# A new order of the step on four engines, and one step for beginning, loop and end

## The chip, the cores and the metric

The kernel runs on one core of a Trainium2 chip. The time is that of the device in microseconds (us); less is better. A core has a matrix engine (PE, TensorE), a vector engine (DVE, VectorE), an activation engine (ACT, ScalarE), GpSimd (POOL) and SyncE (SP), which issues DMAs. Each runs its own instructions strictly in order and waits on semaphores that others raise.

## What is computed

A gated block of 32 sequences of 64 tokens with 128 features: cross attention, then a mixture of experts, all in float32.

```python
x = x + tanh(g_xattn[0]) * xattn(layernorm(x), ctx, w_q, w_k, w_v, w_o)   # 16 heads of 8
x = x + tanh(g_ffn[0]) * ffn(layernorm(x), Wr, Wg, Wu, Wd, Sg, Su, Sd, expert_bias)

# ffn: 8 experts of 64 features, 2 of them for each token, and a shared one of 128
logits = xf @ Wr + expert_bias
top_v, top_i = top_k(logits, 2);  probs = softmax(top_v)
rw = zeros.at[token, top_i].set(probs)
h = silu(xf @ Wg) * (xf @ Wu)                  # per expert
out = einsum('te,ted->td', rw, h @ Wd) + silu(xf @ Sg) * (xf @ Su) @ Sd
```

## The kernel before, in words

The 2048 tokens are 16 tiles of 128 (two sequences each). A tile passes through all engines over four steps, so in a step s each engine works on several tiles at once. The parts, with their names in the code:

- Attention. PE makes queries, keys and values from the loaded context and x (`projections`, L712 to 716). ACT copies them out of PSUM (`copy_queries_and_keys`, `copy_values`), POOL spreads the keys over four heads' columns (`masked_keys`, L457). PE makes the scores (`scores`, L730), DVE their maximum over all 16 heads (`maximum`, L555) and subtracts it in two halves (`shift`, L562); ACT takes the exponentials with the first layernorm's reciprocal root as scale (`exponentials`, L347). PE transposes them (`probs_transposed`, L740), ACT copies (`copy_probs`, L351), PE sums the denominators and weighs the values (L754, L765), DVE takes the reciprocal and the product (L569, L573), PE projects (`output_projection`, L771), DVE adds (`first_residual`, L579).
- Layernorms. DVE takes statistics and mean (`first_stats`, `first_mean`, L537, L546, ahead by two tiles; `second_stats`, `second_mean`, L586, L592), POOL the reciprocal root by an addition and a power (`inverse_root`, L447, L451). DVE applies the second norm (`second_norm`, L596), PE transposes it (L777), ACT and DVE split it into a rounded part and a rest (L355, L601).
- Experts. The features are two parts: f = 0 (six experts, 384 columns, and for `up` the router's 8) and f = 1 (two experts and the shared one, 256). Gate and up are three matmul passes each (`three_passes`, L781 to 783). ACT takes the tanh (L359), DVE makes sg from it and hu from sg and up (`gated` L621, `gated_up` L630), POOL weighs hu by the router's share (`weigh`, L247). PE transposes (`products_transposed`, L811), ACT copies (`copy_products`, L369), PE does the down projection (`down`, L821), DVE adds (`second_residual`, L635).
- Router. DVE adds the bias and takes maximum and index (`router_top`, `router_index`, L607 to 617), ACT the ratio of the two best (`top_ratio`, L365), POOL the shares and the weight of each expert (`router_weights`, L461 to 480).

The order of every engine is written out by hand: `beginning`, then `step(s, k)` for s = 2 and 3, a loop over steps 4 to 13 (two steps a pass, s in a register and k = 4 or 5 as its stand-in), steps 14 and 15, and `ending`. Beginning and ending are orders of their own: in the beginning, tile 1's scores have banks of their own (ps_g and ps_u, otherwise for gate and up); in the ending, tile 15's gate and up use scores banks, and DVE does two of the weighings. `keep_warm` multiplies zeros on PE while it would have nothing to do. Instructions in the loop wait against a value that is worked out in a register.

## Time and profile before

| | before |
|---|---|
| median of 3 runs | 170.38 us (170.17 to 170.49) |
| the profiled execution | 170.09 us |
| its span, first to last instruction | 168.3 us |
| PE, PE's weight loads | 139.7 us (83%), 114.8 us (68%) |
| DVE | 128.4 us (76%) |
| POOL | 96.7 us (57%) |
| ACT | 87.1 us (52%) |
| chain that ended last | DVE 41%, PE 38%, issue 10%, DMA 4% |

The span is shorter than the time of the same execution by 1.79 us, which lie around the instructions. The shares of busy time are means over beginning, loop and end. Matmuls are pipelined and their ends are modelled, so PE's busy time is not PE at its peak. In the rows of a timeline the first number is the start in us, the second the duration; in brackets stand the engine's idle time before it and what ended it.

### The profile page before, as it was taken

To read this page: it belongs to the slowest core of one execution; us is meant where nothing else is said; L and a number is where in the kernel's file an instruction comes from. 1 tells how busy PE (TensorE), PEld (TensorE's weight loads), DVE (VectorE), ACT (ScalarE), POOL (GpSimd) and SP (SyncE) were. 2 spreads that over 40 slices of the span, in tenths; PEclk is the share of its full clock that TensorE was granted. 3 is DMA by queue.
4 is the path that set the end of the run, shared out by engine and by line. 5 is a ranking of instruction groups with operands and counts; after the bars stand their busy time and mean duration, and the time that the engine had idled before them with its cause. 6 is when DMAs were issued, how large, how long until landed. Compare 5 with 4: busy or idle time off the path is not lost.

```text
span 168.3 us, 5022 instructions
## 1 busy us (share of the span) xinstructions
PE 139.7 (83%) x1780; PEld 114.8 (68%) x1780; DVE 128.4 (76%) x341; ACT 87.1 (52%) x262; POOL 96.7 (57%) x233
## 2 busy tenths in 40 slices
PE   7769867798888988888888898888888997976883
PEld 7549564677767867767767777767677775765762
DVE  3178789888888887878888888878788888858470
ACT  3378455573828373754728273846638282813141
POOL 0447558493839476583838385764838474452660
PEclk9999999999999999999999999999999999999999
DMA  4961010101001010101000010101000000000001
GB/s 142 327 243 35 4 31 0 33 6 38 11 19 31 16 31 0 47 0 47 0 19 28 16 31 16 31 0 47 0 16 0 19 0 19 0 19 2 16 0 31
DMA packets 5483, 5.77 MB, mean 34 GB/s; under 512 B 608, under 2 KB 4832, under 8 KB 5472
## 3 DMA queue, kind: packets, MB, share of 16 engines
q1 hardware_dynamic: 4896, 4.31, 8.3%
q10 hardware_dynamic: 576, 1.31, 2.3%
q8 instruction: 7, 0.11, 0.3%
q14 instruction: 4, 0.03, 0.1%
HBM read 4.57 MB, written 1.05 MB: 33 GB/s over the span
## 4 chain that ended last, share of the span: by engine, by line
DVE 41%; PE 38%; issue 10%; DMA 4%; POOL 2%; DVEq 2%; ACT 1%; ACTq 1%; POOLq 0%
PE ps_o L821 10%; DVE row_max L555 10%; PE ps_u L781 7%; DVE rden L569 6%; PE ps_o L771 5%; DVE hu L630 4%; DMA ctx<-ctx_x 4%; DVE x_all L579 3%; PE ps_u L783 3%; PE ps_u L782 3%; DVE x2ln L596 2%; DVE oT L573 2%; PE ps_s L740 2%; DVE x2l L601 2%; DVE probs L562 2%
## 5 line engine op out<-in xcount | busy, mean ns | idle before, releaser
L347 ACT ACTIVATE probs<-probs,rstd 128x512 f32<-128x512 f32 x32 | 23.1, 728 | 12.1 <-DVE probs L562 12.0
L447 POOL TENSOR_TENSOR ve<-mv,pows 128x1 f32<-128x1 f32 x32 | 6.1, 191 | 38.9 <-DVE mv L546 29.4
L781 PE MATMUL ps_u<-we_lo,x2h 128*128 128x256 f32 (+1 forms) x31 | 12.7, 411 | 15.7 <-DVE x2l L601 10.2
L355 ACT CAST x2h<-ps_g 128x128 fp32r<-128x128 f32 x15 | 4.0, 265 | 36.6 <-PE ps_g L777 36.6
L457 POOL TENSOR_TENSOR km<-kT,ca 128x512 f32<-128x512 f32 x16 | 16.7, 1042 | 10.3 <-ACT kT L326 10.3
L247 POOL TENSOR_TENSOR hw<-hu,rw 128x384 f32<-128x384 f32 (+1 forms) x30 | 21.9, 734 | 0.3 <-DVE hu L630 0.2
L821 PE MATMUL ps_o<-we,hT 128*128 128x128 f32 x160 | 20.6, 275 | 0.7 <-ACT hT L369 0.7
L562 DVE TENSOR_TENSOR probs<-ps_s,row_max 128x512 f32<-128x512 f32 x30 | 20.5, 686 | 0.5
L451 POOL TENSOR_TENSOR rstd<-ve,pows 128x1 f32<-128x1 f32 (+1 forms) x32 | 17.9, 560 | 4.7 <-POOL ve L447 2.3
L781 PEld LDWEIGHTS ps_u<-we_lo,x2h 128*128 128x128 f32 x31 | 5.8, 186 | 21.6 <-DVE x2l L601 11.7
L821 PEld LDWEIGHTS ps_o<-we,hT 128*128 128x128 f32 x160 | 19.2, 191 | 1.2 <-issue 1.2
L359 ACT ACTIVATE th<-ps_g 128x256 f32<-128x256 f32 (+1 forms) x31 | 13.2, 427 | 13.0 <-PE ps_g L783 13.0
L351 ACT COPY pT<-ps_s 128x512 f32<-128x512 f32 x32 | 18.8, 595 | 0.8 <-PE ps_s L740 0.8
L555 DVE TENSOR_REDUCE row_max<-ps_s 128x16 f32<-128x1024 f32 x15 | 18.3, 1217 | 1.0 <-PE ps_s L730 0.9
L740 PE MATMUL ps_s<-cb,probs 128*128 128x128 f32 x128 | 16.7, 273 | 0.0
L630 DVE TENSOR_TENSOR hu<-sg,ps_u 128x256 f32<-128x256 f32 (+1 forms) x31 | 14.9, 481 | 1.8
L569 DVE RECIPROCAL rden<-ps_o 128x128 f32<-128x128 f32 x16 | 15.0, 940 | 0.6 <-PE ps_o L765 0.6
L740 PEld LDWEIGHTS ps_s<-cb,probs 128*128 128x128 f32 x128 | 14.4, 141 | 0.2
L621 DVE SCALAR_TENSOR_TENSOR sg<-th,ps_g 128x256 f32<-128x256 f32 (+1 forms) x31 | 14.4, 465 | 0.2 <-ACT th L359 0.2
L474 POOL TENSOR_SCALAR pick<-cb,top_atf,top_p 128x8 f32<-128x8 f32 x32 | 12.6, 402 | 2.4 <-POOL top_p L469 1.8
L335 ACT COPY vx<-ps_qkv 64x64 f32<-64x64 f32 x64 | 13.3, 208 | 0.6
L635 DVE SCALAR_TENSOR_TENSOR x_all<-ps_o,g_half,x_all 128x128 f32 (+1 forms) x16 | 5.6, 350 | 10.2 <-PE ps_o L821 10.2
(101 smaller groups left out, 333.3 us busy)
## 6 DMA issues: line engine op xcount, KB each, us to landing
ctx<-ctx_x SPq DMA_DIRECT2D x14, 128.0 KB, 2.1
out<-x_all SPq DMA_DIRECT2D x16, 64.0 KB, 1.5
x_all<-x ACTq DMA_DIRECT2D x1, 768.0 KB, 9.6
we<-w_ffn SPq DMA_DIRECT2D x1, 576.0 KB, 9.4
we<-w_ffn SPq DMA_DIRECT2D x1, 388.0 KB, 6.6
ca<-consts_a SPq DMA_DIRECT2D x1, 258.0 KB, 3.4
ctx<-ctx_x ACTq DMA_DIRECT2D x2, 128.0 KB, 5.2
x_all<-x ACTq DMA_DIRECT2D x1, 256.0 KB, 5.7
```

What stands on the lines that cost most here:

```text
L247: eng.tensor_tensor(hw[:, part[f]].rearrange("p (e f) -> p e f", f=FE), hu[:, part[f]].rearrange("p (e f) -> p e f", f=FE), rw[:, e0:e1].r ...
L347: act.activation(half, half, ACT.Exp, scale=rstd1[:, bass.ds(t, 1)]).then_inc(probs_ready[c], 1)
L351: act.copy(pT[:, 4 * c:4 * c + 4, :], s_banks[c].rearrange("p (c t) -> p c t", t=P)).then_inc(pT_copied[c], 1)
L451: pool.tensor_tensor(rstd, ve, pows[:, 0:1], ALU.pow).then_inc(rstd_ready, 1)
L457: pool.tensor_tensor(km[:, k % 2, :, :, :], keys, mask, ALU.mult).then_inc(km_ready, 1)
L555: top_of = dve.tensor_reduce(row_max[:].rearrange("p (q h) -> p q h", h=4), ps_s[:, :, 0:4 * SEQ].rearrange("p q (h k) -> p q h k", k=SEQ) ...
L562: dve.tensor_tensor(probs[:, k % 2, heads, :].rearrange("p (q h) k -> p q h k", h=4), scores_half(k, c).rearrange("p q (h k) -> p q h k", ...
L569: dve.reciprocal(rden[:], D).then_inc(rden_done, 1)
L630: dve.tensor_tensor(hu[:, part[f]], sg[:, part[f]], gu_banks(f, k)[1][:, 0:width[f]], ALU.mult) \
L740: mm = pe.transpose(s_banks[c][:, P * i:P * (i + 1)], probs[:, k % 2, h:h + 2, :].rearrange("p h k -> p (h k)"), ident)
L781: pe.matmul(out_cols, x2h[:], we_lo[:, cols], start=True, stop=False)
L821: mm = pe.matmul(Y2, hT[:, c, :], we[:, E_D + P * c:E_D + P * (c + 1)], start=(c == 0), stop=(c == CHUNKS - 1))
```

## The change

Beginning and ending are gone: every engine runs one and the same `step` from s = -2 to 19, with the tiles left out that don't exist. The step has a new order on all four engines. (k is s outside the loop.)

```diff
-        def run_steps(eng, beginning, step, ending):
-            beginning()
-            for s in range(2, 4):
+        def run_steps(eng, step):
+            for s in range(-2, 4):
                 step(s, s)
             with eng.Fori(4, last - 2, 2) as s:
                 step(s, 4)
                 step(s + 1, 5)
-            for s in range(last - 1, last + 1):
+            for s in range(last - 1, last + 5):
                 step(s, s)
-            ending()
```

ACT: the keys are copied first, the queries after the exponentials, the values last and for the tile of the next step; the top ratio stands between the copies of the products.

```diff
             def step(s, k):
-                copy_values(s, k)
                 if exists(k - 2):
                     copy_second_norm(s - 2, k - 2)
-                exponentials(s, k, 0)
                 if exists(k + 1):
-                    copy_queries_and_keys(s + 1, k + 1)
-                exponentials(s, k, 1)
-                if exists(k - 2):
-                    top_ratio(s - 2, k - 2)
+                    copy_keys(s + 1, k + 1)
+                if k == -1:
+                    copy_queries(0, 0)
+                    gate_factors()
+                if exists(k):
+                    exponentials(s, k, 0)
+                if exists(k - 2):
                     tanh(s - 2, k - 2, 0)
+                if exists(k):
+                    exponentials(s, k, 1)
+                if exists(k + 1) and k >= 0:
+                    copy_queries(s + 1, k + 1)
+                if k in (0, 1):
+                    round_weights(k)
+                if exists(k):
+                    copy_probs(s, k, 0)
                 if exists(k - 3):
                     copy_products(s - 3, k - 3, 0)
+                if exists(k - 2):
+                    top_ratio(s - 2, k - 2)
+                if exists(k - 3):
                     copy_products(s - 3, k - 3, 1)
-                copy_probs(s, k, 0)
+                if exists(k):
+                    copy_probs(s, k, 1)
                 if exists(k - 2):
                     tanh(s - 2, k - 2, 1)
-                copy_probs(s, k, 1)
+                if exists(k + 1):
+                    copy_values(s + 1, k + 1)
```

POOL: `router_weights` is cut in three. `top_share` (the denominator and its power) stays in step s for tile s-2; `top_picks` (the second share, the index as a number, the two picks) and `router_weights` (their sum) follow in the next step, for tile s-3, and both weighings behind them.

```diff
             def step(s, k):
-                if exists(k + 2):
-                    first_inverse_root(s + 2, k + 2)
                 if exists(k - 3):
+                    top_picks(s - 3, k - 3)
+                if exists(k + 1):
+                    first_inverse_root(s + 1, k + 1)
+                if exists(k - 3):
+                    router_weights(s - 3, k - 3)
+                    weigh(pool, s - 3, k - 3, 0)
                     weigh(pool, s - 3, k - 3, 1)
                 if exists(k + 1):
                     masked_keys(s + 1, k + 1)
-                if exists(k - 2):
-                    router_weights(s - 2, k - 2)
-                second_inverse_root(s - 1)
-                if exists(k - 2):
-                    weigh(pool, s - 2, k - 2, 0)
+                if k in (0, 1):
+                    split_weights(k)
+                if exists(k - 2):
+                    top_share(s - 2, k - 2)
+                if exists(k - 1):
+                    second_inverse_root(s - 1)
```

DVE, the new step whole (`router_top` is cut in `router_logits` and `router_max`), and the wait that is added:

```diff
+            def step(s, k):
+                if exists(k - 2):
+                    second_norm(s - 2, k - 2)
+                if exists(k - 4):
+                    second_residual(s - 4, k - 4)
+                if exists(k):
+                    maximum(s, k)
+                if exists(k - 2):
+                    second_norm_rest(s - 2, k - 2)
+                if exists(k):
+                    shift(s, k, 0)
+                    shift(s, k, 1)
+                if exists(k - 1):
+                    inverse_denominators(s - 1, k - 1)
+                    attention_output(s - 1, k - 1)
+                if exists(k - 2):
+                    router_logits(s - 2, k - 2)
+                    gated(s - 2, k - 2, 0)
+                    router_max(s - 2, k - 2)
+                    gated_up(s - 2, k - 2, 0)
+                if exists(k - 1):
+                    first_residual(s - 1, k - 1)
+                    second_stats(s - 1, k - 1)
+                if exists(k - 2):
+                    router_index(s - 2, k - 2)
+                if exists(k - 1):
+                    second_mean(s - 1, k - 1)
                 if exists(k + 2):
                     first_stats(s + 2, k + 2)
                 if exists(k - 2):
+                    gated(s - 2, k - 2, 1)
+                if exists(k - 2):
+                    gated_up(s - 2, k - 2, 1)
                 if exists(k + 2):
                     first_mean(s + 2, k + 2)
...
             def gated_up(t, k, f):
...
-                if k >= last - 1:
+                if k >= last - 1 or (f == 0 and k >= 1):
                     dve.wait_ge(hw_ready[f], t)
```

PE: scores of every tile go to the scores banks, so those of tile 1 now wait for the copies of tile 0's transposed probabilities, too.

```diff
             def step(s, k):
-                scores(s, k)
-                denominators(s - 1, k - 1)
-                weighted_values(s - 1, k - 1)
-                if exists(k - 2):
-                    second_norm_transposed(s - 2, k - 2)
+                if exists(k):
+                    scores(s, k)
                 if exists(k + 1):
                     projections(s + 1, k + 1)
-                if exists(k - 2):
+                if k == -1:
+                    pe.wait_ge(consts_in[1], 16)
+                    keep_warm(4, ps_u)
+                if exists(k - 2):
+                    second_norm_transposed(s - 2, k - 2)
+                if exists(k - 1):
+                    denominators(s - 1, k - 1)
+                    weighted_values(s - 1, k - 1)
+                if k in (0, 1):
+                    keep_warm(10 - 4 * k, ps_u)
+                if exists(k - 2):
+                    gate(s - 2, k - 2, 0)
                     up(s - 2, k - 2, 0)
-                    gate(s - 2, k - 2, 0)
+                if exists(k):
+                    probs_transposed(s, k, 0)
                 if exists(k - 3):
                     products_transposed(s - 3, k - 3, 0)
                     products_transposed(s - 3, k - 3, 1)
-                probs_transposed(s, k, 0)
-                probs_transposed(s, k, 1)
-                output_projection(s - 1, k - 1)
+                if exists(k - 1):
+                    output_projection(s - 1, k - 1)
+                if exists(k):
+                    probs_transposed(s, k, 1)
+                if k in (0, 1):
+                    keep_warm(3, ps_u)
                 if exists(k - 2):
                     gate(s - 2, k - 2, 1)
                     up(s - 2, k - 2, 1)
```

SP issues the loads of context from step 0 on (`exists(k + 2) and k >= 0`) and the stores of tile s-4 as before; the loads of constants and weights stand ahead of the steps, as do ACT's first loads, the memsets and PE's first products with zeros.

## Rows read from the trace of the kernel before

**Rows 1.** Busy time by stage: the ten loop steps; us and (instructions) per engine, PEclk, DMA

```profile
38.65:131.83 93.18, 81.63 (x1088) 66.85 (x1084) 76.34 (x210) 52.02 (x160) 58.98 (x141) 1.00 0.07 20
```

**Rows 2.** The timeline of DVE in one loop step

```profile
104.00 1.22 DVE L555 TENSOR_REDUCE row_max<-ps_s 128x16 f32<-128x1024 f32 x1
...
105.25 0.69 DVE L562 TENSOR_TENSOR probs<-ps_s,row_max 128x512 f32<-128x512 f32 x1
...
105.86 0.17 DVE L546 BATCH_NORM_AGGREGATE mv<-st 128x2 f32<-128x6 f32 x1
...
105.95 0.26 DVE L601 TENSOR_TENSOR x2l<-ps_g,x2h 128x128 fp32r<-128x128 f32 x1
...
111.05 0.39 DVE L621 SCALAR_TENSOR_TENSOR sg<-th,ps_g 128x256 f32<-128x256 f32 x1
...
111.54 0.42 DVE L630 TENSOR_TENSOR hu<-sg,ps_u 128x256 f32<-128x256 f32 x1
...
112.47 0.35 DVE L635 SCALAR_TENSOR_TENSOR x_all<-ps_o,g_half,x_all 128x128 f32 x1 [0.51 <-PE ps_o L821]
...
113.12 0.35 DVE L596 TENSOR_SCALAR x2ln<-x_all,mv,rstd 128x128 f32 x1
```

**Rows 3.** The timeline of ACT in the same step

```profile
106.15 0.73 ACT L347 ACTIVATE probs<-probs,rstd 128x512 f32<-128x512 f32 x1 [0.80 <-DVE probs L562]
...
107.72 0.30 ACT L365 ACTIVATE e<-top 128x1 f32<-128x1 f32 x1
...
107.92 0.47 ACT L359 ACTIVATE th<-ps_g 128x384 f32<-128x384 f32 x1
...
108.29 0.74 ACT L369 COPY hT<-ps_s 128x384 f32<-128x384 f32 x2
...
108.91 0.61 ACT L351 COPY pT<-ps_s 128x512 f32<-128x512 f32 x1
...
110.31 0.38 ACT L359 ACTIVATE th<-ps_g 128x256 f32<-128x256 f32 x1 [0.79 <-PE ps_g L783]
```

**Rows 4.** The timeline of PE in the same step

```profile
107.44 0.72 PE L811 MATMUL ps_s<-cb,hw 128*128 128x128 f32 x5
...
108.00 1.04 PE L740 MATMUL ps_s<-cb,probs 128*128 128x128 f32 x8
...
110.70 0.39 PE L781 MATMUL ps_u<-we_lo,x2h 128*128 128x256 f32 x1 [0.43 <-DVE hu L630]
...
111.16 1.27 PE L821 MATMUL ps_o<-we,hT 128*128 128x128 f32 x10
...
112.36 0.69 PE L730 MATMUL ps_s<-km,qT 32*64 32x256 f32 x16
```

**Rows 5.** The timeline of the beginning: POOL, ACT and DVE

```profile
6.44 1.04 POOL L457 TENSOR_TENSOR km<-kT,ca 128x512 f32<-128x512 f32 x1 [5.49 <-ACT kT L326]
...
7.81 0.57 POOL L451 TENSOR_TENSOR rstd<-ve,pows 128x1 f32<-128x1 f32 x1
...
12.25 0.82 ACT L319 CAST we_hi<-we 128x776 fp32r<-128x776 f32 x1
...
19.91 1.26 POOL L435 TENSOR_TENSOR we_lo<-we,we_hi 128x512 fp32r<-128x512 f32 x1
...
19.98 1.28 DVE L596 TENSOR_SCALAR x2ln<-x_all,mv,rstd 128x128 f32<-128x128 f32 x1
...
21.17 1.21 DVE L555 TENSOR_REDUCE row_max<-ps_s 128x16 f32<-128x1024 f32 x1
```

**Rows 6.** The timeline of the end: POOL and DVE

```profile
139.47 1.40 POOL L247 TENSOR_TENSOR hw<-hu,rw 128x384 f32<-128x384 f32 x2
...
140.88 1.21 DVE L555 TENSOR_REDUCE row_max<-ps_s 128x16 f32<-128x1024 f32 x1
...
165.97 0.35 DVE L635 SCALAR_TENSOR_TENSOR x_all<-ps_o,g_half,x_all 128x128 f32<-128x128 f32 x1 [2.39 <-PE ps_o L821]
```

**Rows 7.** Register operations of DVE's sequencer at the second norm's line

```profile
L596 DVEq FUSED_REGOPS  x5: 69/69/69, 38.3 to 113.0; - x5
```

More of the change, by code:

```diff
@@ L279, in step @@
                     store(s - 4, k - 4)
-            def ending():
-                for t in range(last - 3, last + 1):
-                    store(t, t)
-            run_steps(sp, beginning, step, ending)
+            run_steps(sp, step)
             sp.wait_ge(stored, 16 * n_tiles)
@@ L289, in _, with gate_factors @@
         def _(act):
-            def beginning():
-                load_context(act, 0, 0)
-                load_x(act, 0)
-                load_context(act, 1, 1)
-                load_x(act, 1)
-                act.wait_ge(wq_centred, 1)
-                act.activation(wq[:], WQ, ACT.Copy, scale=SCALE).then_inc(wq_ready, 1)
-                act.wait_ge(vx_zeroed, 1)
-                for t in range(2):
-                    copy_queries_and_keys(t, t)
-                    copy_values(t, t)
+            load_context(act, 0, 0)
+            load_x(act, 0)
+            load_context(act, 1, 1)
+            load_x(act, 1)
+            act.wait_ge(wq_centred, 1)
+            act.activation(wq[:], WQ, ACT.Copy, scale=SCALE).then_inc(wq_ready, 1)
+            act.wait_ge(vx_zeroed, 1)
+            def gate_factors():
                 act.wait_ge(consts_in[1], 16)
@@ L871, in step @@
                     down(s - 3, k - 3, 1)
[L873 to L902 removed]
+            run_steps(pe, step)
 def kernel(x, ctx_1024, g_xattn, g_ffn, L0_xattn_w_q, L0_xattn_w_k, L0_xattn_w_v, L0_xattn_w_o, L0_ffn_Wr,
```

348 lines of the change are left out of this document (78 added, 270 removed).

## The prediction, made before the change was run

> **What bounds the kernel now.** I read first the busy time by stage. The ten loop steps (4 to 13) fill 93.18 us, 9.32 each, and the granted TensorE clock is 1.00 there, and DVE is busy 76.34 us, PE 81.63, POOL 58.98, ACT 52.02 [rows 1]. A tenth of it: a step of 9.32 us holds 8.16 us of PE, 7.63 of DVE, 5.90 of POOL and 5.20 of ACT, and no engine is full (PE's matmuls overlap, so its share says least): the order holds the step up, not the work. The timeline of one step then shows how. I count a step from the start of its maximum (M), 104.00 here. DVE waits 0.51 us for PE's down projection before the second residual, and only then come the second norm and the next maximum [rows 2]; PE waits 0.43 for hu before the last up projection [rows 4]. One tile's gate, up, down, residual, norm and maximum thus stand in one line through PE and DVE, with the router's three short steps and the reciprocal between. The chain of waits repeats this in every step.
>
> **What the change does to a step.** It leaves the arithmetic of a tile alone. Second residual moves from the end of step s (tile s-3) to the start of the next one (tile s-4, behind the second norm), so no down projection is waited for; logits, maximum and index of the router go behind the reciprocal and between gated halves; POOL's picks and both weighings go into the next step; PE does gate before up and splits the two transposes of the probabilities around the products. I walk the new order with the spacings of the rows. A spacing is the time to the next start on a full engine; it is some 0.1 less than the duration, since the next starts before the last ends (ACT: 107.92 + 0.47 against 108.29 [rows 3]).
>
> Common head: maximum 1.25, rest of the second norm 0.17, first shift 0.69, hand-over to ACT 0.2 (105.94 to 106.15) = 2.3 us after M the first exponential starts [rows 2, 3]. From there:
> - PE's loop: exponential 0.73 and 0.1 hand-over = 3.13; four of eight transposes, 0.45; five product transposes 0.56; output projection, two passes at the transposes' 0.11, 0.22; four transposes 0.45; second gate and up, 0.46 each; down 1.20; the next scores 0.69 and 0.1: 7.72 us to the next M [rows 3, 4].
> - ACT's loop: exponential 0.63, tanh 0.37, exponential 0.63, copy of queries 0.15 (estimate: x2l's 0.26 on as many elements, less the overlap), probabilities 0.5, two products 0.62, top ratio 0.20, probabilities 0.5, second tanh 0.38 = 6.3 after M [rows 3]; then 0.1 hand-over and DVE's second gated half 0.49, and by their durations less 0.1 gated up 0.32, first mean 0.1, second norm 0.25, second residual 0.25 = 7.8 [rows 2].
> - DVE alone: 7.63 [rows 1].
> - POOL: DVE's second mean comes at 6.0 (7.63 less what stands behind it: the 1.4 of the line above and 0.2, an estimate, for the first statistics). Addition and power take 1.0 with their hand-overs, so the second root of tile s-1 ends at 7.0. Of POOL's 5.90 the two weighings are 1.40 and the masked keys 1.04 [rows 5, 6], the rest 3.46 of short operations; top share and second root, each an addition and a power of 0.57 [rows 5], are 1.5 of it and over, so 1.9 come ahead of the weighings: these end at 10.3, or with hand-overs 11.0, 3.2 into the next step. PE wants them at 3.6. The new wait of the first gated-up on the first weighing (queued behind it on DVE: first residual and all after it) is over at 2.6, and DVE reaches it at 4.5. Cover 0.4 us on PE; beyond it the step grows one for one.
>
> What else is moved costs nothing: SP's loads wait for the same projections, two steps ahead of use, and a store goes out when its residual is done, behind a load that has long been issued. The copy of values moves to the end of ACT's step, before the next projection wants it (7.2 against 7.6).
>
> **Beginning.** POOL now takes the first root of tile 0 ahead of its masked keys. The root needs x and ends at 8.38, so the keys end at 9.42 instead of 7.48 [rows 5]: +1.94, and with scores 0.69 and hand-overs M(0) is 10.35. Tile 1 no longer has scores banks of its own, so it waits for tile 0's copies: maximum and first shift 1.9, hand-over 0.2, two exponentials 1.35, queries 0.15, rounding of weights 0.82 [rows 5], two copies 1.1, scores and hand-overs 0.9 = 6.4: M(1) 16.75. Then tile 0's second norm stands ahead of M(2), behind its root on POOL, which stands behind the second split of the weights: 3.6 to the rounding, 0.6 for it (0.82 by 512 of 776 columns, and a hand-over), split 1.26, root 0.9, norm 0.4 and a hand-over: M(2) **23.6**, against 21.17 [rows 5]. Two written-out steps, the first without a residual (7.5 + 7.8), give M(4) 38.9, against 38.65 where the window of rows 1 begins. The loop: 38.9 + 79.5 = 118.4. Step 14 has no first statistics any more, 7.6: M(15) 126.0, against 140.88 [rows 6].
>
> **Ending.** Before, 25.09 us lie between M(15) and the start of the last residual [rows 6]. Walked by the same spacings: x2ln of tile 14 at 7.2, its gate at 8.9, tile 15's second norm at 13.5, tile 14's weighings on POOL to 16.7, tile 15's second up at 18.0, its picks and weighings (all on POOL now, one after the other) to 21.8, then transposes (0.35), copy (0.4), down and hand-overs (0.8): 23.4. Losing DVE's two weighings costs about 1 us against the old ending, and the shorter last steps give back 2.7. Bounds 22 to 26.
>
> **The sum.** 126.0 + 23.4 + 2.33 (last residual's start to the end of the span, 168.3 - 165.97) = 151.7 us of span, + 1.79 outside it (170.09 - 168.3) = 153.5 against the profiled run, + 0.29 (median 170.38 against 170.09) = **153.8 us**.
>
> **A rule against it.** While POOL split weights from 19.91 to 21.17, DVE's second norm, elsewhere 0.35, took 1.28 and ended just after POOL [rows 2, 5]. In the new order it starts DVE's step while POOL is in its short operations; the rows bound the price by 0 and by POOL's longest short one, 0.57, and I take 0.1, held in the 0.2 above. The Trainium skill ("GPSIMD Engine Reference", Key points) says that GpSimd shares its SBUF interfaces with VectorE and contends with its two-port instructions; the trace agrees, with the 1.28. By that rule alone each step would pay up to 0.57, some 5 us in all.
>
> **Rivals.**
> 1. *Sequencers don't keep up* (0.17). With two thirds of the register operations unhidden a step is 8.6 to 8.8, and the time 159.5 to 164. For it: the loop's DVE is to be nearly full, with more waits between short instructions. Against: in the rows now, x2l follows its predecessors with no gap.
> 2. *The beginning costs more* (0.08). PE's four zero products after tile 0's projections are done before 7.2, and the scores come at 9.5: a wait longer than any in the rows. If the granted clock fell to 1.2 GHz, scores and four transposes on the chain (0.69 + 0.6) would double: +1.3, and up to +4 if it came back late: 155 to 158. The Trainium skill ("TensorE: Matmul & The Clock Gate", Part 1: The HAM clock gate) says that an idle array is clocked at half rate; the rows of before, at 1.00, don't show it.
> 3. *The change does little* (0.04): one more loop through POOL (weighing late, PE's products late, down late) takes the old one's place, and the step stays above 9: 166 to 171, half of it within 0.2%.
> 4. *Slower* (0.05): the second norm is caught behind the weighings and masked keys, 1.40 + 1.04 = 2.4 us a step, for DVE stands still and POOL, already through, runs on: 13 x 2.4 = 31 us, 185. It decides when the norm comes over 1.9 us (POOL's short operations) after its root; slower than before from 1.3 us a step. Against it: in my walk it comes 0.1 to 0.2 after the root.
>
> **How the numbers follow.** Forecast (step 7.75 to 8.3, ending 22 to 26: 151 to 158) 0.64, rivals 0.17, 0.08, 0.04, 0.05, and 0.02 below. The range 150.8 to 161.5 holds the forecast, rival 2 and half of rival 1: 0.8. Within 0.2%, about what a measurement can tell, 0.02; slower 0.05; faster 0.93.
>
> **What would show it.** Right: maxima 7.8 to 8.1 apart in the loop; DVE's wait for the down projection gone, a short wait for the second tanh in its place; M(0) near 10.35, M(2) near 23.6, M(4) within 1 us of before; the last residual 22 to 26 after M(15). Wrong: DVE waiting at the second norm for POOL or for its root (rival 4), PE waiting for the weighings at the products (rival 3), a granted clock below 1.00 near 10 us (rival 2), unexplained gaps between short DVE instructions (rival 1).

## The result and the profile after

The changed kernel takes **149.83 us** (median of four executions, 149.23 to 150.60) against 170.31 us in the runs of before beside them: a ratio of 0.88, 95% interval 0.8752 to 0.8848. The direction was right and the size too small: 153.8 had been said, 150.8 as the lower end of the range.

The profiled execution took 149.23 us with a span of 147.4 us. Busy time and the shares of the chain that ended last (the page of the changed kernel, parts 1 and 4):

```profile
span 147.4 us, 5066 instructions
PE 135.8 (92%) x1800; PEld 115.4 (78%) x1800; DVE 120.9 (82%) x338; ACT 86.1 (58%) x262; POOL 97.7 (66%) x235
DVE 56%; ACT 14%; issue 13%; POOL 5%; PE 5%; DMA 4%; DVEq 1%; ACTq 0%; POOLq 0%
```

PE's part of the chain fell from 38% to 5%. By stage, the ten loop steps (maximum of tile 4 to maximum of tile 14), which answer to [rows 1]; the columns are the same:

```profile
37.46:113.00 75.54, 75.02 (x1060) 64.29 (x1060) 72.69 (x206) 50.07 (x157) 57.44 (x137) 1.00 0.09 25
```

The window ends a little ahead of the tenth step's end: the maxima lie at 37.46 and 114.53, so ten steps take 77.07 us, 7.71 each instead of 9.32. DVE is busy for 72.69 of the 75.54 us, some 7.4 us a step. Before it was 76.34 of 93.18 [rows 1], 7.6 a step: nearly the same work, with the gaps closed. Of the 20.9 us by which the span is shorter, the ten loop steps give 16.1 (93.18 to 77.07); the rest lies in the ending (2.0), step 14 (1.5) and the beginning (1.2). One step of DVE (the timeline, start and duration in us, idle time before it in brackets):

```profile
83.81 1.21 DVE L473 TENSOR_REDUCE row_max<-ps_s 128x16 f32<-128x1024 f32 x1
84.94 0.28 DVE L519 TENSOR_TENSOR x2l<-ps_g,x2h 128x128 fp32r<-128x128 f32 x1
85.14 1.27 DVE L480 TENSOR_TENSOR probs<-ps_s,row_max 128x512 f32<-128x512 f32 x2
86.34 0.94 DVE L487 RECIPROCAL rden<-ps_o 128x128 f32<-128x128 f32 x1
...
87.53 0.15 DVE L525 TENSOR_TENSOR logits<-ps_u,cb 128x8 f32<-128x8 f32 x1
87.60 0.54 DVE L541 SCALAR_TENSOR_TENSOR sg<-th,ps_g 128x384 f32<-128x384 f32 x1
88.06 0.16 DVE L531 MAX8 top<-logits 128x8 f32<-128x8 f32 x1
88.24 0.55 DVE L550 TENSOR_TENSOR hu<-sg,ps_u 128x384 f32<-128x384 f32 x1
...
89.16 0.30 DVE L504 BATCH_NORM_STATS2 st<-x_all 128x6 f32 x1
...
89.44 0.16 DVE L537 FIND_INDEX8 top_at<-top,logits 128x8 uint32<-128x8 f32 x1
89.56 0.18 DVE L510 BATCH_NORM_AGGREGATE mv<-st 128x2 f32<-128x6 f32 x1
89.70 0.29 DVE L462 BATCH_NORM_STATS2 st<-x_all 128x6 f32 x1
90.00 0.42 DVE L541 SCALAR_TENSOR_TENSOR sg<-th,ps_g 128x256 f32<-128x256 f32 x1
...
90.95 0.32 DVE L514 TENSOR_SCALAR x2ln<-x_all,mv,rstd 128x128 f32 x1
91.18 0.35 DVE L555 SCALAR_TENSOR_TENSOR x_all<-ps_o,g_half,x_all 128x128 f32 x1
91.44 1.22 DVE L473 TENSOR_REDUCE row_max<-ps_s 128x16 f32<-128x1024 f32 x1
```

No row has a bracket: the wait for the down projection ahead of the second residual [rows 2] is gone. ACT, PE and POOL beside it (three excerpts of the same kernel's timelines):

```profile
86.00 0.72 ACT L307 ACTIVATE probs<-probs,rstd 128x512 f32<-128x512 f32 x1 [1.16 <-DVE probs L480]
...
89.06 0.62 ACT L311 COPY pT<-ps_s 128x512 f32<-128x512 f32 x1
89.54 0.43 ACT L319 ACTIVATE th<-ps_g 128x256 f32<-128x256 f32 x1
```

```profile
87.27 0.71 PE L698 MATMUL ps_s<-cb,hw 128*128 128x128 f32 x5
...
89.31 1.28 PE L708 MATMUL ps_o<-we,hT 128*128 128x128 f32 x10
90.52 0.69 PE L626 MATMUL ps_s<-km,qT 32*64 32x256 f32 x16
```

```profile
85.51 1.41 POOL L228 TENSOR_TENSOR hw<-hu,rw 128x384 f32<-128x384 f32 x2
86.87 1.04 POOL L402 TENSOR_TENSOR km<-kT,ca 128x512 f32<-128x512 f32 x1
89.01 0.19 POOL L406 TENSOR_TENSOR den<-e,pows 128x1 f32<-128x1 f32 x1 [1.09 <-ACT e L323]
```

From the first exponential (86.00) to the end of the second tanh (89.54 + 0.43 = 89.97) ACT has no gap, and DVE's second gated half starts at 90.00. PE's scores end at 91.21, 0.23 us ahead of the maximum that wants them. POOL's weighings end at 86.92, 3.11 after the maximum, and PE's products start 3.46 after it. Of DVE's waits for PE's scores and down projections these are left (waits by line: us in total, times, longest), two at the beginning and two in the ending:

```profile
DVE row_max L473 <- PE ps_s L626: 5.4, 2, 3.1
DVE x_all L555 <- PE ps_o L708: 4.1, 2, 3.7
```

### The profile page after: what moved, and what is told of

It is laid out like the page before. It is cut to its first block, busy times and chain, and to the rows that moved or that the text cites. A ratio compares the mean times of both kernels' runs of the same rounds, so it can differ in the third digit from the quotient of the medians.

```text
span 147.4 us, 5066 instructions
## 1 busy us (share of the span) xinstructions
PE 135.8 (92%) x1800; PEld 115.4 (78%) x1800; DVE 120.9 (82%) x338; ACT 86.1 (58%) x262; POOL 97.7 (66%) x235
## 4 chain that ended last, share of the span: by engine, by line
DVE 56%; ACT 14%; issue 13%; POOL 5%; PE 5%; DMA 4%; DVEq 1%; ACTq 0%; POOLq 0%
DVE row_max L473 12%; DVE probs L480 11%; DVE rden L487 7%; ACT probs L307 5%; DVE sg L541 5%; DMA x_all<-x 4%; DVE hu L550 3%; DVE x_all L497 3%; ACT pT L311 2%; DVE x_all L555 2%; ACT hT L327 2%; DVE st L462 2%; DVE x2ln L514 2%; DVE x2l L519 2%; ACT th L319 2%
## 5 line engine op out<-in xcount | busy, mean ns | idle before, releaser
L473 DVE TENSOR_REDUCE row_max<-ps_s 128x16 f32<-128x1024 f32 x16 | 19.5, 1216 | 5.4 <-PE ps_s L626 5.4
L228 POOL TENSOR_TENSOR hw<-hu,rw 128x384 f32<-128x384 f32 (+1 forms) x32 | 22.5, 724 | 1.3
L708 PE MATMUL ps_o<-we,hT 128*128 128x128 f32 x160 | 20.5, 275 | 0.2 <-ACT hT L327 0.2
L634 PE MATMUL ps_s<-cb,probs 128*128 128x128 f32 x128 | 20.0, 279 | 0.6
L550 DVE TENSOR_TENSOR hu<-sg,ps_u 128x384 f32<-128x384 f32 (+1 forms) x32 | 15.6, 488 | 2.1
L406 POOL TENSOR_TENSOR den<-e,pows 128x1 f32<-128x1 f32 x16 | 3.1, 191 | 20.1 <-ACT e L323 20.1
L327 ACT COPY hT<-ps_s 128x384 f32<-128x384 f32 (+1 forms) x32 | 14.0, 437 | 4.2 <-PE ps_s L698 4.2
L541 DVE SCALAR_TENSOR_TENSOR sg<-th,ps_g 128x384 f32<-128x384 f32 (+1 forms) x32 | 15.4, 481 | 1.0 <-ACT th L319 0.6
L319 ACT ACTIVATE th<-ps_g 128x384 f32<-128x384 f32 (+1 forms) x32 | 14.3, 448 | 2.8 <-PE ps_g L677 2.7
L675 PE MATMUL ps_g<-we_lo,x2h 128*128 128x384 f32 (+1 forms) x32 | 12.9, 404 | 1.0 <-DVE x2l L519 0.9
L626 PE MATMUL ps_s<-km,qT 32*64 32x256 f32 x256 | 11.0, 399 | 2.9 <-POOL km L402 2.3
```

The source lines that it names most:

```text
L228: eng.tensor_tensor(hw[:, part[f]].rearrange("p (e f) -> p e f", f=FE), hu[:, part[f]].rearrange("p (e f) -> p e f", f=FE), rw[:, e0:e1].r ...
L319: act.activation(th[:, part[f]], ps_g[:, 0:width[f]], ACT.Tanh, scale=0.5).then_inc(th_ready[f], 1)
L473: dve.tensor_reduce(row_max[:].rearrange("p (q h) -> p q h", h=4), ps_s[:, :, 0:4 * SEQ].rearrange("p q (h k) -> p q h k", k=SEQ), AX.X, A ...
L541: dve.scalar_tensor_tensor(sg[:, part[f]], th[:, part[f]], 1.0, ps_g[:, 0:width[f]], ALU.add, ALU.mult).then_inc(sg_done[f], 1)
L550: dve.tensor_tensor(hu[:, part[f]], sg[:, part[f]], ps_u[:, 0:width[f]], ALU.mult) \
L634: mm = pe.transpose(s_banks[c][:, P * i:P * (i + 1)], probs[:, k % 2, h:h + 2, :].rearrange("p h k -> p (h k)"), ident)
```

## The experiments

All are the changed kernel with one edit, unless said otherwise. "Step" is the mean of the ten loop steps, from the maxima of tiles 4 and 14 in each trace. The ratio is to the runs of before taken beside that kernel (medians 170.3 to 172.3).

| kernel | median us | ratio to before, 95% | step us |
|---|---|---|---|
| before | 170.31 | 1 | 9.32 |
| after | 149.83 | 0.875 to 0.885 | 7.71 |
| e3, router whole on POOL | 175.1 | 1.012 to 1.033 | 9.20 |
| e10, router ahead on DVE | 166.98 | 0.970 to 0.985 | 8.85 |
| e12, PE's old order | 161.98 | 0.940 to 0.954 | 8.43 |
| e2, residual back | 149.73 | 0.866 to 0.885 | 7.65 |
| e1, written out | 148.86 | 0.860 to 0.880 | 7.59 |
| e9, four edits | 146.74 | 0.854 to 0.863 | 7.58 |

### Which part of the change made the gain

**e2: the second residual back at the end of DVE's step.**

```diff
                 if exists(k - 2):
                     second_norm(s - 2, k - 2)
-                if exists(k - 4):
-                    second_residual(s - 4, k - 4)
...
                     first_mean(s + 2, k + 2)
+                if exists(k - 3):
+                    second_residual(s - 3, k - 3)
```

> The changed kernel with the second residual back at the end of DVE's step, for tile s-3 and so right behind its down projection. Theory A (the down projection now ends 6.8 us after the maximum, before DVE comes to the end of its step at 7.2, so the wait is gone by PE's order and not by moving the residual): within 0.5 us of 149.8. Theory B (the residual's move took the wait of 0.5 us per step away): 0.4 to 0.6 per step more, 154 to 156.

Measured: 149.73, step 7.65, as theory A had it. With the other orders in place, the move brings nothing. The wait of [rows 2] went because the down projection now ends earlier in the step (89.31 + 1.28 = 90.59, DVE's residual at 91.18), not because the residual was put out of its way.

**e3: POOL's router in one piece again, ahead of the second root.**

```diff
-                if exists(k - 3):
-                    top_picks(s - 3, k - 3)
                 if exists(k + 1):
                     first_inverse_root(s + 1, k + 1)
                 if exists(k - 3):
-                    router_weights(s - 3, k - 3)
                     weigh(pool, s - 3, k - 3, 0)
...
                     top_share(s - 2, k - 2)
+                    top_picks(s - 2, k - 2)
+                    router_weights(s - 2, k - 2)
                 if exists(k - 1):
                     second_inverse_root(s - 1)
```

> The changed kernel with POOL's router in one piece again: top share, picks and weights of tile s-2 in step s, ahead of the second root of tile s-1; the weighings stay in the next step. Theory A (the second root comes in time for the second norm only because the picks are behind it): picks and sum, 1.6 us with their gaps, push the root to 8.6 us after the maximum, the next maximum to 9.1 to 9.4: 1.4 to 1.7 per step more, 166 to 173. Theory B (POOL has 1.8 us of a step free, so its inner order is indifferent): within 2 us of 149.8.

Measured: 175.1 us, 1 to 3% slower than the kernel before. DVE stands still ahead of the second norm in each step (its timeline, and the line of the waits: us in total, times, longest):

```profile
93.01 0.17 DVE L468 BATCH_NORM_AGGREGATE mv<-st 128x2 f32<-128x6 f32 x1
94.70 0.35 DVE L513 TENSOR_SCALAR x2ln<-x_all,mv,rstd 128x128 f32 x1 [1.52 <-POOL rstd L396]
```

```profile
DVE x2ln L513 <- POOL rstd L396: 21.7, 16, 1.5
```

The wait takes 1.5 us of a step that is 1.5 longer, as theory A had it (1.4 to 1.7). The step, 9.20, is still a little shorter than before (9.32); what makes the whole slower than before is the ending, 29.0 us from the maximum of tile 15 to the last residual against 25.1, with the granted clock at 0.77 from 150 to 165 us. Picks, weights and their hand-overs stand ahead of the root on which the next maximum hangs. In the new order DVE's norm follows the root at once, so whatever POOL does ahead of it goes into the step in full.

**e10: the router's three short steps on DVE ahead of the reciprocal again.**

```diff
                     shift(s, k, 1)
+                if exists(k - 2):
+                    router_logits(s - 2, k - 2)
+                    router_max(s - 2, k - 2)
+                    router_index(s - 2, k - 2)
                 if exists(k - 1):
                     inverse_denominators(s - 1, k - 1)
```

(and out of their places further down)

> The changed kernel, but with the router's logits, maximum and index on DVE back together ahead of the reciprocal of the softmax's sum, as in the kernel before. Theory A (DVE's order matters for what stands ahead of the reciprocal): the logits wait for PE's up projection, and with maximum and index they keep the reciprocal, the second copy of the probabilities and with it the attention's output back by 0.6 to 0.8 us per step, 15 steps: 156 to 158. Theory B (the gain was the router on POOL alone, and DVE has room for any order): less than 1 us, 150 to 151.

Measured: 166.98 us, step 8.85. The mechanism is the expected one, the price was more, 1.14 us a step instead of 0.6 to 0.8. DVE's timeline of a step that ends with the loop's return, and the reciprocal of the same step in the changed kernel (between the maxima at 76.01 and 83.81):

```profile
83.88 1.22 DVE L473 TENSOR_REDUCE row_max<-ps_s 128x16 f32<-128x1024 f32 x1
...
87.12 0.17 DVE L525 TENSOR_TENSOR logits<-ps_u,cb 128x8 f32<-128x8 f32 x1 [0.56 <-PE ps_u L677]
87.38 0.17 DVE L531 MAX8 top<-logits 128x8 f32<-128x8 f32 x1
...
87.73 0.16 DVE L537 FIND_INDEX8 top_at<-top,logits 128x8 uint32<-128x8 f32 x1
87.81 0.94 DVE L487 RECIPROCAL rden<-ps_o 128x128 f32<-128x128 f32 x1
...
88.99 0.55 DVE L541 SCALAR_TENSOR_TENSOR sg<-th,ps_g 128x384 f32<-128x384 f32 x1
89.64 0.56 DVE L550 TENSOR_TENSOR hu<-sg,ps_u 128x384 f32<-128x384 f32 x1
...
90.56 0.29 DVE L504 BATCH_NORM_STATS2 st<-x_all 128x6 f32 x1
90.96 0.18 DVE L510 BATCH_NORM_AGGREGATE mv<-st 128x2 f32<-128x6 f32 x1
...
92.89 1.22 DVE L473 TENSOR_REDUCE row_max<-ps_s 128x16 f32<-128x1024 f32 x1
```

```profile
78.53 0.95 DVE L487 RECIPROCAL rden<-ps_o 128x128 f32<-128x128 f32 x1
```

The reciprocal starts 3.93 us after the maximum instead of 2.52: 0.56 of wait for the up projection, and 87.81 - 87.12 = 0.69 for the router's instructions, which follow each other and wait for each other's results, are most of it. What I had not seen is how little is won where they were taken out. From reciprocal to next maximum it is 5.08 us here and 83.81 - 78.53 = 5.28 in the changed kernel, which has all three steps in that stretch: 0.2 there, against 1.4 ahead of the reciprocal. (In the steps without the return it is 4.92 against 5.11.) Maximum and index cost nothing of it. From the first gated half to its product with up it is 0.64 in the changed kernel, with the maximum between them (87.60 to 88.24), and 0.65 here without it; from the second norm's statistics to their mean it is 0.40 with the index between (89.16 to 89.56) and 0.40 without. In these places DVE waits for its own last result anyway.

**e4: DVE's router index left out** (the picks then take expert 0 for every token; POOL's wait for the index goes with it).

```diff
-                pool.wait_ge(top_ready, t + 1)
...
                 if exists(k - 2):
-                    router_index(s - 2, k - 2)
+                    pass
```

> The changed kernel without the router's index on DVE (0.22 us of spacing, two instructions); the picks go by a constant instead, so each token's weights go to the wrong experts, and the work of all other engines is as before. Theory A (DVE's instructions fill the step): 0.15 to 0.25 us per step less, 145.5 to 147.5. Theory B (PE's or ACT's loop holds the step): within 0.5 us of 149.8.

Measured: 149.82, step 7.71, unchanged. The 0.15 to 0.25 us a step of theory A did not come. It fits e10 (the index filled a wait), but by itself it doesn't tell a filled wait from a step that another engine holds: ACT's row of work without a gap gives the same answer.

**e12: PE's step in its old order.** Scores, denominators, values, transposed second norm, projections, up, gate, products, both transposes of the probabilities, output projection and the rest.

```diff
-                if exists(k - 2):
-                    second_norm_transposed(s - 2, k - 2)
                 if exists(k - 1):
                     denominators(s - 1, k - 1)
                     weighted_values(s - 1, k - 1)
...
+                if exists(k - 2):
+                    second_norm_transposed(s - 2, k - 2)
+                if k >= 2 and exists(k + 1):
+                    projections(s + 1, k + 1)
                 if exists(k - 2):
-                    gate(s - 2, k - 2, 0)
                     up(s - 2, k - 2, 0)
+                    gate(s - 2, k - 2, 0)
```

> The changed kernel, but with PE's step in the order of the kernel before: scores, denominators, values, transpose of x2, projections, up, gate, products, both transposes of the probabilities, output projection, second gate, second up, down. Theory A (PE's order is worth little, POOL's the most): products wait for the weighings a little longer and the gate comes 0.27 us later to the tanh, 0.1 to 0.2 us per step, 151 to 152.5. Theory B (PE's order carried a good part of the gain): 0.5 us per step or more, 156 and above.

Measured: 161.98 us, step 8.43. Theory A, that PE's order was worth little, falls. Two lines each of PE and DVE show why:

```profile
90.25 0.64 PE L648 MATMUL ps_o<-pT,cb 128*32 128x128 f32 x16 [0.52 <-DVE x_all L555]
...
91.27 0.33 PE L671 MATMUL ps_g<-cb,x2ln 128*128 128x128 f32 x1
```

```profile
90.11 1.22 DVE L473 TENSOR_REDUCE row_max<-ps_s 128x16 f32<-128x1024 f32 x1
91.94 0.29 DVE L519 TENSOR_TENSOR x2l<-ps_g,x2h 128x128 fp32r<-128x128 f32 x1 [0.61 <-ACT x2h L315]
```

The denominators write the bank that the second residual reads, and the residual now stands late, behind the second norm. So PE waits, and the second norm's transpose, queued behind them on PE, comes 1.16 us after the maximum instead of 0.29 (84.10 in the changed kernel). ACT's rounding and DVE's x2l, which stands ahead of the shifts, come late by the same chain: x2l starts 1.83 after the maximum instead of 1.13, and the step grows by 0.72. So PE's new order is the counterpart of the residual's new place on DVE; whether the old order would cost less with the residual back at its old place was not run.

Undoing the router's split on POOL costs 25.3 us, the router's places on DVE 17.2 and PE's order 12.2, together 54.6, against a gain of 20.5 us for all of it. The parts don't add: each is worth that much only while the others are in place. ACT's new order was undone in no run, so what it carries is not shown.

### What the step is made of now

**e1: the loop written out.**

```diff
         def run_steps(eng, step):
-            for s in range(-2, 4):
-                step(s, s)
-            with eng.Fori(4, last - 2, 2) as s:
-                step(s, 4)
-                step(s + 1, 5)
-            for s in range(last - 1, last + 5):
+            for s in range(-2, last + 5):
                 step(s, s)
```

> The changed kernel with the loop over steps 4 to 13 written out, so that no wait goes against a register and there is no jump. Theory A (DVE's own instructions fill the step; register waits and the jump are what lies between 7.71 us in the loop and 7.51 to 7.57 in the written-out steps): ten steps of 7.4 to 7.57, 1.4 to 3 us less, 146.5 to 148.4. Theory B (the loops through PE and ACT of 7.7 to 7.8 hold the step, as the prediction had it): only the jump goes, 0.5 to 1.0 us less.

Measured: 148.86 us, steps 7.58 to 7.60 without alternation, where the changed kernel's go 7.64 and 7.81 in turn: 0.17 to 0.19 once per pass of two steps for the loop's return, and 0.05 in each step. Register waits and the loop's return together cost 0.12 per step (7.71 against 7.59). The time is theory B's, at its upper end; the step comes just short of theory A's. A written-out step, two lines each of ACT and DVE (its maximum starts at 83.26):

```profile
85.40 0.73 ACT L302 ACTIVATE probs<-probs,rstd 128x512 f32<-128x512 f32 x1 [0.85 <-DVE probs L475]
...
88.93 0.43 ACT L314 ACTIVATE th<-ps_g 128x256 f32<-128x256 f32 x1
```

```profile
84.63 1.28 DVE L475 TENSOR_TENSOR probs<-ps_s,row_max 128x512 f32<-128x512 f32 x2
...
89.39 0.42 DVE L536 SCALAR_TENSOR_TENSOR sg<-th,ps_g 128x256 f32<-128x256 f32 x1
```

The first exponential starts 0.77 us after the first shift; in the changed kernel's loop it is 0.86 (85.14 to 86.00), up to 0.89 in the other steps. The second gated half on DVE starts 0.03 after the second tanh ends (88.93 + 0.43 = 89.36) and 0.12 after DVE's own work ahead of it (the statistics, to 89.27): ACT's loop sets this step.

**e7: written out, and the second tanh ahead of the second copy of the probabilities on ACT.**

```diff
-                if exists(k):
-                    copy_probs(s, k, 1)
                 if exists(k - 2):
                     tanh(s - 2, k - 2, 1)
+                if exists(k):
+                    copy_probs(s, k, 1)
```

> The written-out kernel of before with one more edit: on ACT the second tanh goes ahead of the second copy of the probabilities. Theory B' (ACT's loop holds the step: first exponential to second tanh back to back, then DVE's second gated half to the next maximum; the index lay in a gap of DVE and DVE's own order is 0.1 us behind): the second tanh ends 0.47 us earlier, the step falls from 7.58 to DVE's 7.45 to 7.5, 0.8 to 1.3 us less, 147.5 to 148.1. Theory A (DVE's instructions fill the step): within 0.4 us of 148.9.

Measured: 149.13, step still 7.59. DVE's second gated half comes 5.96 us after the maximum instead of 6.13, but the next maximum then waits for PE's scores, which start at 91.33 and take 0.69, and it starts at 92.13. The number is theory A's, but not for its reason: DVE waits. In the written-out kernel ACT's loop and PE's tie.

**e8: four passes on zeros more on PE, ahead of the second gate** (0.37 us by their spacing).

```diff
                     pe.wait_ge(sg_done[0], t + 1)
+                    if in_register(t):
+                        keep_warm(2, ps_g)
```

> The changed kernel with two products of zeros (four passes, 0.45 us) more on PE in each of the ten loop steps, ahead of the second gate. Theory B' (PE's loop has 0.1 to 0.2 us of room: the scores end 0.1 us before DVE comes to their maximum): 0.25 to 0.35 per step more, 2.5 to 3.5 us. Rival (PE's loop is the binding one, as the prediction's 7.72 would have it): 4.5 us more; rival (PE's loop is far from it): under 1 us.

Measured: 152.89 (one execution), step 7.91. Of 0.37 us a step 0.20 shows, less than the 0.25 to 0.35 expected (the rest of the 3 us lies in beginning and ending, at a lower granted clock), so PE has 0.17 to spare in a loop step, near the 0.23 between the end of the scores and the maximum.

### Beginning, ending and the granted clock

The changed kernel's executions differ by over 1 us: 149.23 and 149.41 with a mean granted clock of 1.00, 150.26 and 150.60 with 0.989. The window table of e4's profile, one of the lower ones, shows the place (the third number from the end is the granted clock):

```profile
10.00:13.00 3.00, 3.00 (x26) 2.37 (x26) 2.09 (x3) 0.35 (x2) 0.75 (x2) 0.53 0.25 95
13.00:16.00 3.00, 3.00 (x27) 3.00 (x26) 0.80 (x3) 2.40 (x5) 1.60 (x2) 0.90 0.15 44
```

After PE's wait for the masked keys (2.0 us in e4, 2.3 in the changed kernel) the clock falls to 0.53, the level of 1.2 GHz for nearly all of the 3 us, and the maximum of tile 1 comes 6.83 us after that of tile 0, against 6.13 at full clock (7.07 in the profiles of e7, e8 and e12).

**e5: masked keys of tile 0 ahead of the first root on POOL.**

```diff
+                if k == -1:
+                    masked_keys(0, 0)
                 if exists(k + 1):
                     first_inverse_root(s + 1, k + 1)
...
-                if exists(k + 1):
+                if exists(k + 1) and k >= 0:
                     masked_keys(s + 1, k + 1)
```

> The changed kernel with POOL's masked keys of tile 0 ahead of its first root in step -1, as in the old beginning. Theory C (the keys wait 1.9 us for x through the root, PE has nothing to do meanwhile, and in some executions its clock falls to 1.2 GHz then): the first maximum 1.8 to 2.0 us earlier, all later ones with it, and a granted clock of 1.00 in every run: 147.2 to 148.0. Rival D (the weights' arrival at about 11.5 us sets the beginning): 0 to 0.8 us less.

Measured: 149.08 us (147.60 to 149.19). The maximum of tile 0 starts at 9.15 instead of 10.27, and all behind it about as much earlier. That is 1.1 us and not the 1.8 to 2.0 of theory C, and it is known only roughly: in the eleven profiles with the changed kernel's beginning this maximum starts anywhere from 9.99 to 10.87. The clock of 1.00 in every run did not come either: in the profiled execution the clock fell in the ending instead, where PE waits 1.47 us for POOL's last weighings:

```profile
140.00:145.00 5.00, 3.30 (x15) 2.56 (x15) 0.36 (x2) 0.84 (x2) 1.61 (x4) 0.77 0.05 13
145.00:148.00 3.00, 0.00 (x0) 0.00 (x0) 0.22 (x1) 0.00 (x0) 0.00 (x0) 0.50 0.08 22
```

The last down projection took 2.31 us there, against 1.35 in the changed kernel.

**e6: 13 zero products instead of 4 in PE's wait at the beginning.**

```diff
-                    keep_warm(4, ps_u)
+                    keep_warm(13, ps_u)
```

> The changed kernel with 13 instead of 4 products with zeros on PE between the projections and the scores of tile 0, about 2 us more of them, in time that PE spends waiting. Theory C (that wait lets the clock fall in some executions, which costs 1.0 to 1.2 us): every run at 1.00 and 149.2 to 149.6. Rival E (the clock falls for another reason or at another place): runs at 0.99 and 150.3 to 150.6 remain.

Measured: 149.94 (149.03 to 150.47), no gain. The beginning was at full clock, and the ending at 0.91 and then 0.50 in the profiled execution. There are two such waits, and keeping PE at work in one leaves the other.

**e11: zero products in both waits** (13 at the beginning, six ahead of the last tile's products).

```diff
-                    keep_warm(4, ps_u)
+                    keep_warm(13, ps_u)
...
+                if k - 3 == last:
+                    keep_warm(6, ps_qkv)
```

> The changed kernel with 13 instead of 4 zero products in PE's wait for tile 1's masked keys, and six more ahead of the last tile's products, where PE waits for the last weighings. Theory A (the runs that are about 1 us longer are those in which the granted clock falls after one of these two waits, and nothing else sets them apart): every run at a granted clock of 0.997 or more, 149.0 to 149.5. Theory B (other places or causes): some runs still at 0.99 or less and 150 or more.

Measured: all six executions at a clock of 1.00, from 149.23 to 149.88, median 149.61. The clock did as expected, the time a little less: the long end of the spread is gone (150.60 to 149.88), the short end has not moved, 0.65 us of spread is left at full clock, and the 0.2 us between the medians lie within the spread.

**e9: four edits together.** e1, e5, and, in the last step, half of the last tile's weighing on DVE beside POOL's half and six zero products on PE (of the edits only the split is shown here):

```diff
-                    weigh(pool, s - 3, k - 3, 1)
+                    if k - 3 != last:
+                        weigh(pool, s - 3, k - 3, 1)
...
+                if k - 3 == last:
+                    weigh(dve, last, last, 1)
```

> The changed kernel with four edits put together: the loop written out, tile 0's masked keys ahead of the first root on POOL, half of the weighing of the last tile moved from POOL to DVE in the last step, and six zero products on PE in its wait ahead of the last tile's products. From the runs so far: written out -1.0 us (steps of 7.58 instead of 7.71), keys first -1.1 (maximum of tile 0 at 9.15 instead of 10.27), the split about -0.5, a granted clock that does not fall -0.3 to -0.5. Theory A (the four gains stand in different stages and add): 146.0 to 146.9. Theory B (the beginning's gain is taken back by the ending's clock or by the ending's own chain): 147.6 to 148.2.

Measured: **146.74 us**, all six executions between 146.62 and 146.95. The time is inside what was expected, its terms are not. Tile 4's maximum starts 1.55 us earlier (35.91), the loop is 1.22 shorter, and from the maximum of tile 15 to the last residual it is 0.26 *longer* (119.30 to 142.62, 23.32 against 23.06; in e11, with the zero products but without the split, it is 23.04). The split weighing lost: POOL's half takes 1.07 us beside DVE's half, where every other one of this size in the trace takes 0.83, and since both halves now end together, transposes and copies of the first no longer run beside the weighing of the second. DVE's and POOL's lines in the timeline:

```profile
138.85 0.43 DVE L223 TENSOR_TENSOR hw<-hu,rw 128x256 f32<-128x256 f32 x1 [0.90 <-POOL rw L424]
```

```profile
138.89 1.07 POOL L223 TENSOR_TENSOR hw<-hu,rw 128x384 f32<-128x384 f32 x1
```

Without the split, some 0.25 us more should be won (an estimate from 23.32 and 23.04); this wasn't run.

## Why the prediction was right and where it was wrong

Measured less predicted, stage by stage, in the profiled execution (M(i) is the start of tile i's maximum):

| stage | predicted | measured | difference |
|---|---|---|---|
| to M(0) | 10.35 | 10.27 | -0.08 |
| M(0) to M(2) | 13.25 | 12.61 | -0.64 |
| M(2) to M(4) | 15.3 | 14.58 | -0.72 |
| loop, M(4) to M(14) | 79.5 | 77.07 | -2.43 |
| M(14) to M(15) | 7.6 | 7.51 | -0.09 |
| M(15) to the last residual | 23.4 | 23.06 | -0.34 |
| after it and outside the span | 4.12 | 4.13 | 0 |

All but the last have the same sign, and the sum, -4.3, is the error.

**The mechanism was right.** PE's and ACT's loops lie side by side at 7.6 (e7), with DVE nearly full beside them, and no wait took the place of the one for the down projection. Of the signs, the wait gone, M(0) and the ending came as said; the maxima lie 7.63 to 7.83 apart instead of 7.8 to 8.1, M(2) is 22.88 instead of 23.6, M(4) 1.2 us ahead of before instead of within 1, and in place of the short wait for the second tanh DVE's work just fills the time until it ends (89.99 against 89.97). The walk of POOL was right too: weighings done 3.2 us into the next step (3.11 measured), wanted at 3.6 (3.46). Rivals 1, 3 and 4 didn't come. Rival 4, the second norm caught behind POOL, is what e3 makes, with a part of the router in place of the weighings: 1.5 us a step, over the 1.3 from which the prediction had it slower than before, and it is.

**The step that failed is the loop step of 7.95 us: register waits were counted twice, and at more than they cost.** The hand-over of 0.2 from the first shift to ACT was read from a loop step, 104.00, where the exponential starts 0.90 after the shift [rows 2, 3]. In that trace of before the same spacing is 0.78 to 0.79 in the written-out steps (tiles 2, 3, 14, 15) and 0.89 to 0.90 in all ten loop steps, so the hand-over of 0.2 already held 0.11 that only the loop has. I then carried it into the written-out steps as well, and added an allowance of 0.2 for register waits to the loop step on top, 0.31 in all. e1 puts loop against no loop at 0.12 a step: four returns of 0.17 to 0.19 between the ten steps are 0.07 of it, and 0.05 is left for all register waits of a step together.

The step in parts, as predicted and as the rows of the changed kernel have it (and e1, which has no registers):

| part of ACT's loop | predicted | loop | written out |
|---|---|---|---|
| maximum to first exponential | 2.30 | 2.19 | 2.14 |
| to the second gated half on DVE | 4.10 | 4.00 | 3.99 |
| to the next maximum | 1.41 | 1.44 | 1.45 |
| loop's return; predicted: register waits | 0.20 | 0.08 | 0 |

In the first row x2l is one more small item: it moves the shift from 1.25 to 1.33 after the maximum (1.37 written out), where I had put 1.42. The spacing from shift to exponential came out near what was predicted in the loop (0.86 against 0.89) and 0.12 under it in the written-out steps. In the second row, the second tanh's hand-over is 0.03 instead of 0.1. (The forecast of 7.95 took 7.75 for the sum of the first three rows, the middle of its three loops.) Against e1's 7.59 that sum was 0.16 too large, 1.6 us over the ten steps, and the allowance of 0.20 against 0.12 makes 0.8: together the loop's 2.4. The written-out step from M(3) was put at 7.8 and took 7.57 for the same reason. The rest of the beginning's error, 0.27, 0.37 and 0.49 in the steps to M(1), M(2) and M(3), has other chains in it and was not taken apart. The range fell short for the same reason as the forecast: its lower bound took the step at 7.75, the sum of loops that held oversized hand-overs, as a floor.

**The beginning.** M(0) came where it was said, 10.27 against 10.35, but in part by luck: the prediction gave the whole delay of 1.94 to the first root ahead of the masked keys, and e5, which undoes that, gives 1.12 us back, e9 1.52, of the 1.86 by which M(0) lies behind the 8.41 of before. What the other 0.3 to 0.7 are stays open, and the scatter of M(0) (9.99 to 10.87) is as large. Rival 2 (clock falls after PE's wait near 8 us) came half true: in some executions, at 0.7 to 0.9 us for tile 1 (6.83 and 7.07 against 6.13), not at 1.3 to 4 and not in the profiled one. The Trainium skill ("TensorE: Matmul & The Clock Gate", Part 1: The HAM clock gate) says that an idle array is clocked at half rate; e4's 0.53 after such a wait agrees, and the changed kernel's 1.00 after the same wait, 2.3 us there, shows that it needn't happen.

**The ending** came within 0.34 by two errors that partly cancel: tile 15's last weighings end 20.98 us after its maximum, where I had 21.8, and from there to the last residual it takes 2.08 instead of 1.6, since a copy of 0.83 in two pieces and a down projection of 1.35 follow each other.

**The rule on POOL and DVE** cost nothing: the second norm takes 0.31 to 0.35 us in all sixteen steps, with no trace of the 1.28 of [rows 5], for POOL is in its short operations or waits when it runs. The evidence for the rule was better than the prediction had it, which put the norm at 0.35 elsewhere. In the trace of before three more norms ran beside POOL's weighings, at 28.93, 140.26 and 149.28, and took 0.84, 0.70 and 0.70; all four ended 0.08 to 0.09 us after POOL did. The Trainium skill ("GPSIMD Engine Reference", Key points) says that GpSimd shares its SBUF interfaces with VectorE and contends with VectorE instructions that have two SBUF inputs; e9's two halves of a weighing agree (1.07 against 0.83), in one instance.

**What the profile couldn't have told** without the walk is which part matters. I named the residual's move first; e2 shows that it is worth nothing once the rest is in place, and e3, e10 and e12 that the router's split on POOL (25 us), its places on DVE (17) and PE's order (12) carry each other.

## What to carry to other kernels

When a loop is walked from rows, take each hand-over from a step of the same kind (written out or in the loop), and don't add an allowance for something that the row already holds: compare the same spacing in both kinds of step in the trace before you price it. Steps of a loop are not all alike either: compare steps with the loop's return only with others that have it. Short dependent instructions cost least between two long ones that depend on each other, and most in a row of their own ahead of what the next engine waits for. An order that is spread over several engines has to be judged as a whole: undoing one part of it can cost nothing, or more than the whole change gained.

## What the runs showed of the hardware

- ACT's first exponential started later after DVE's shift in a loop step, where its wait goes against a register, than in a written-out step: 0.89 to 0.90 us against 0.78 to 0.79 in the kernel before, 0.86 to 0.89 against 0.77 to 0.78 in the changed one. The return of the loop cost 0.17 to 0.19 us per pass.
- The granted clock fell to the 1.2 GHz level after waits of PE of 2.0 us (beginning, e4) and 1.5 us (ending, e5), but in some executions only, and the mean clock stayed at 1.00 in all six with zero products in both waits (e11).
- DVE's maximum and index of eight logits cost nothing between two dependent instructions of its own (0.64 us with the maximum between, 0.65 without; 0.40 with the index and without), and 0.69 us with the logits when they follow each other.
- A second norm on DVE that started beside a wide product on POOL ended 0.08 to 0.09 us after it and took 0.70 to 1.28 us instead of 0.31 to 0.35 (four times in the kernel before).
- POOL's product of 128x384 took 0.83 us as a rule and 1.07 with DVE at the other half (e9, once).
